# Graph layer pair on one core: tiles from slot 11, three dense buffer sets, four tile banks, a longer ring of sums

**Profiler page.** One profiled execution on the slowest core, in us unless ns is written; L12 is line 12 of the kernel. 1 busy time (PEld: TensorE's weight loads), 2 busy tenths in 40 slices (PEclk: granted clock), 3 DMA queues, 4 the chain that ended last, 5 costly groups with the idle time before them and its releaser, 6 DMA issues.

```text
span 1486.7 us, 42761 instructions
## 1 busy us (share of the span) xinstructions
PE 1253.3 (84%) x14234; PEld 870.0 (59%) x14234; DVE 1050.8 (71%) x4419; ACT 777.3 (52%) x2317; POOL 1047.0 (70%) x1089
## 2 busy tenths in 40 slices
PE   3562889888898898888988999989998998998974
PEld 2341556656565665666656657656675676666753
DVE  5971778879887587864875886877768677665443
ACT  7520746554646355554554565564556566555331
POOL 7776677777776777777766777777777777676740
PEclk9555899999999999999999999999999999999987
DMA  6459455555555655555433444434444343333420
GB/s 194 114 146 258 139 156 151 159 150 156 151 161 141 166 157 139 159 153 160 126 97 99 112 112 115 112 103 111 113 110 114 105 110 104 100 106 95 114 80 14
DMA packets 210299, 191.95 MB, mean 129 GB/s; under 512 B 25442, under 2 KB 172752, under 8 KB 210080
## 3 DMA queue, kind: packets, MB, share of 16 engines
q1 hardware_dynamic: 170706, 109.64, 26.2%
q0 software_dynamic: 34656, 71.04, 18.0%
q10 hardware_dynamic: 4718, 8.50, 2.0%
HBM read 182.69 MB, written 6.40 MB: 127 GB/s over the span
## 4 chain that ended last, share of the span: by engine, by line
PE 47%; DVE 16%; DMA 12%; issue 6%; ACT 5%; POOL 5%; SPq 5%; ACTq 2%; DVEq 1%
PE chunk_ps L1513 12%; DMA head_attr<-in_attr_dram 11%; PE tile_ps L1498 11%; POOL rows L710 5%; SPq L627 5%; DVE lanes L1003 4%; PE near_ps L1473 3%; PE dense_ps L1544 3%; PE dense_ps L1547 3%; PE near_ps L1485 3%; PE dense_ps L1557 3%; PE group_ps L1463 2%; ACT big L1290 2%; DVE big L1017 2%; PE group_ps L1453 2%
## 5 line engine op out<-in xcount | busy, mean ns | idle before, releaser
L710 POOL DMA_INDIRECT rows<-in_x_dram,src_s x1083 | 1045.9, 966 | 384.7 <-issue 311.8
L1498 PE MATMUL tile_ps<-keys,lanes 128*128 128x392 bf16 (+3 forms) x2100 | 404.9, 319 | 78.9 <-DVE big L1017 47.1
L1290 ACT ACTIVATE big<-tile_ps 128x294 f32 (+4 forms) x700 | 317.1, 467 | 209.3 <-PE tile_ps L1498 173.6
L1003 DVE TENSOR_SCALAR lanes<-ramp,lane_t,parts_t 128x128 bf16<-128x128 f16 x1440 | 377.6, 337 | 2.8 <-PE tile_ps L1498 2.7
L1265 ACT ACTIVATE weighted<-onehot,weight_s 128x32 f32<-128x32 f32 x1084 | 259.0, 310 | 186.9 <-DVE onehot L779 179.0
L1513 PE MATMUL chunk_ps<-big 128*64 128x128 f32 x4312 | 317.3, 283 | 0.3 <-issue 0.3
L1498 PEld LDWEIGHTS tile_ps<-keys,lanes 128*128 128x128 bf16 x2100 | 167.5, 99 | 253.5 <-issue 84.5
L1513 PEld LDWEIGHTS chunk_ps<-big 128*64 128x64 f32 x4312 | 230.4, 137 | 86.6 <-issue 86.6
L1027 DVE TENSOR_TENSOR area<-area,group_ps 128x128 f32 (+11 forms) x271 | 87.6, 323 | 246.5 <-PE group_ps L1463 243.8
L1274 ACT ACTIVATE staged<-near_ps 128x256 f32<-128x256 f32 (+1 forms) x271 | 113.4, 418 | 219.2 <-PE near_ps L1485 218.8
L1017 DVE TENSOR_TENSOR big<-big,tile_ps 128x98 f32 x458 | 150.9, 330 | 96.4 <-ACT big L1290 84.3
(11 more groups left out here) (180 smaller groups left out, 1065.7 us busy)
## 6 DMA issues: line engine op xcount, KB each, us to landing
attr_sb<-in_attr_dram SPq DMA_DIRECT2D x1048, 64.0 KB
head_attr<-in_attr_dram SPq DMA_DIRECT2D x120, 256.0 KB
rows<-in_x_dram,src_s POOLq DMA_INDIRECT x1083
out_dram<-x SPq DMA_DIRECT2D x32, 192.0 KB
attr_sb<-in_attr_dram SPq DMA_DIRECT2D x8, 256.0 KB
plane_i<-in_dst_dram ACTq DMA_DIRECT2D x1, 780.0 KB, 6.7
plane_i<-in_src_dram SPq DMA_DIRECT2D x1, 780.0 KB, 6.5
plane_w<-in_weight_dram ACTq DMA_DIRECT2D x1, 780.0 KB, 9.2
```

Source lines behind the costliest of these rows:

```text
L710: pool.indirect_dma_start(rows[:, i % ROWS_RING, c, :], None, x, bass.IndirectOffsetOnAxis(ap=src_s[:, i, c:c + 1], axis=0)).then_inc(gath ...
L1003: V.tensor_scalar(lanes[:, k % TILE_RING, r, :], ramp[:, 0:P], lane_t[:, g, s:s + 1], parts_t[:, r, g, s:s + 1], ALU.is_equal, ALU.mult)
L1290: S.activation(A[:, half_of[c], :, bass.ds(at + (node + skip), n - skip)], product[:, :, skip:n], ACT.Copy).then_inc(tile_copied, 1)
L1498: ins = T.matmul(tile_ps[v % TILE_BANKS][:, 0:n * BLOCKS], lanes[:, k % TILE_RING, r, :], keys[:, k % TILE_RING, node * BLOCKS:(node + n) ...
```

**Starting point.**

| | before |
|---|---|
| median of 3 runs | 1489.74 us |
| profiled execution / its span | 1488.46 / 1486.7 us |
| TensorE (PE) busy | 1253.3 us, 84% |
| VectorE (DVE) busy | 1050.8 us, 71% |
| ScalarE (ACT) busy | 777.3 us, 52% |
| GpSimd (POOL) busy | 1047.0 us, 70% |
| mean granted TensorE clock | 0.935 |

**Reference program.**

```python
h = x @ w                                           # layer 0
agg = segment_sum(edge_weight[:, None] * h[src], dst, N)
x = layernorm(x + relu(agg + b))
agg = segment_sum(edge_attr, dst, N)                # layer 1
h = relu(concatenate([x, agg], 1) @ W1.T + b1)      # hidden size 256
x = layernorm(x + h @ W2.T + b2)
```

**Patch.**

- 123 head groups instead of 120, so 268 slots instead of 271, and 492 tiles instead of 480. Tiles begin in slot 11 instead of 21, in one half of `A` first, at half the rate until slot 18. The assumed width of a tile falls from 23.8 to 22.5 nodes per full share.
- The setup steps are put in another order, some move from VectorE to ScalarE or TensorE, and each half of `A` is zeroed on its own.
- x is loaded by SyncE in 14 parts, five from slot 9, the rest from slot 20, and the first chunk's product waits for each part alone.
- Head attributes are issued ahead of the other attributes in a slot.
- The tiles have four PSUM banks; the dense part has one bank instead of two, with one of its products per slot, so a unit takes one slot more and a set takes a unit every six slots.
- Once the last chunk is done, a second set of dense buffers (in the space of `A`, with the tile banks) takes units too; the last unit keeps a third. Units are ordered by need. The ring of sums is four units long, not three.

```diff
-HEAD = 120
+HEAD = 123
-RS = 3 * SPAN
+RS = 4 * SPAN
-TILE_BANKS = 3
+TILE_BANKS = 4
+TILE_NODES = 22.5
-FIRST_TILES = 21
+FIRST_TILES = 11
+CHECKED_SLOT = 18
 LAST_TILES = 10
+X_LOAD = 7
+X_EARLY = 5
+X_SLOTS = (9, 20)
...
-                lane_left = min(lane_left, 1.2) + LANE_SHARE
-                if c is None:
+                lane_left = min(lane_left, 1.2) + (LANE_SHARE if i >= CHECKED_SLOT else 0.5 * LANE_SHARE)
+                if c is None and i >= X_SLOTS[1]:
...
-                elif c is not None and h < PAIRS and left >= PAIR_COST:
+                elif c is not None and h < min(PAIRS, pairs_loaded(i)) and left >= PAIR_COST:
...
-    order = sorted(range(UNITS), key=lambda u: (complete(u), u))
-    z_slot = {}
-    at = 0
-    for u in order:
-        z_slot[u] = at = max(at, complete(u))
-        at += 5 if u != order[-2] else 1
+    i, open_from = 0, [0, max(chunk_slot.values()) + 1]
+    while len(order) < UNITS - 1:
+        k = min(range(2), key=lambda k: open_from[k])
+        ready = [u for u in range(UNITS - 1) if u not in z_slot and complete(u) <= i]
+        soon = [u for u in range(UNITS) if u not in z_slot and last_for[u] is not None and complete(u) < i + 6]
+        pick = [u for u in ready if last_for[u] is not None] or [
+            u for u in ready if all(last_for[w] >= i + 6 for w in soon)]
+        if open_from[k] <= i and pick:
+            u = min(pick, key=lambda u: (last_for[u] or NS, complete(u)))
+            order.append(u)
+            z_slot[u], set_of[u], open_from[k] = i, k, i + 6
+        i += 1
+    z_slot[UNITS - 1], set_of[UNITS - 1] = max(i + 1, complete(UNITS - 1)), 2
...
-        buffers = (s1, x1, x1T, hT, x2, dense_ps)
+        buffers = (s1, x1, s1[:, :, :].rearrange("p c d -> p (c d)"), hT, x1, [dense_ps] * 5)
+        free = big[:, BLOCKS * D:BLOCKS * D + 6 * SPAN]
+        late_buffers = (*(free[:, SPAN * k:SPAN * (k + 1)].rearrange("p (c d) -> p c d", d=D) for k in range(2)),
+                        free[:, 2 * SPAN:3 * SPAN],
+                        free[:, 3 * SPAN:5 * SPAN].rearrange("p (k n) -> p k n", k=HALVES),
+                        free[:, 5 * SPAN:6 * SPAN].rearrange("p (c d) -> p c d", d=D), [*tile_ps, tile_ps[0]])
...
+            def load_x(k):
...
+                lo, hi = k * X_LOAD, min((k + 1) * X_LOAD, BLOCKS - 1)
+                sp.dma_start(x_res[:, lo:hi, :], x[lo * P:hi * P, :].rearrange("(h p) d -> p h d", p=P)
+                             ).then_inc(x_loaded, 16)
...
                     sp.wait_ge(near_ready, i + 1)
+                    a = attr_of(i)
+                    if a is not None and a + HEAD_ATTR_RING < HEAD:
+                        load_head_attr(a + HEAD_ATTR_RING)
...
                         load_attr(j)
-                    a = attr_of(i)
-                    if a is not None and a + HEAD_ATTR_RING < HEAD:
-                        load_head_attr(a + HEAD_ATTR_RING)
+                    if i in x_part_at:
+                        load_x(x_part_at[i])
...
-                if i == WIDE_SLOT + 2:
+                if i == 9:
+                    zero_half(1)
+                if i == X_SLOTS[1]:
                     act.wait_ge(temps_done, 1)
-                    for part in range(X_PARTS):
-                        lo, hi = (BLOCKS - 1) * part // X_PARTS, (BLOCKS - 1) * (part + 1) // X_PARTS
-                        S.dma_start(x_res[:, lo:hi, :], x[lo * P:hi * P, :].rearrange("(h p) d -> p h d", p=P)
-                                    ).then_inc(x_loaded, 16)
-                    S.dma_start(x_res[0:LAST_ROWS, BLOCKS - 1, :], x[(BLOCKS - 1) * P:N, :]).then_inc(x_loaded, 16)
...
+                    zero_half(0)
...
+            def hidden(u, k):
+
+                pe.wait_ge(x1T_copied, u.before + 1)
+                if not apart(u, k):
+                    if u.ps[2] is u.ps[3] and k == 1:
+                        pe.wait_ge(hT_ready, HALVES * u.before + 1)
+                    hidden_from_sums(u, k)
+                T.matmul(hidden_bank(u, k), w1_sb[:, 0, k * P:(k + 1) * P], u.x1T[:, 0:u.nb * P], start=False, stop=True
+                         ).then_inc(h_ready, 1)
...
-                if i - 3 in unit_at:
-                    hidden(unit(unit_at[i - 3]))
-                if i - 4 in unit_at:
-                    y(unit(unit_at[i - 4]))
+                for k in reversed(range(HALVES)):
+                    if i - 3 - k in unit_at:
+                        hidden(unit(unit_at[i - 3 - k]), k)
+                if i - 5 in unit_at:
+                    y(unit(unit_at[i - 5]))
```

More of the change, by code:

```diff
@@ L44 @@
 WIDE = 256
-FIRST_TILES = 21
+FIRST_TILES = 11
+CHECKED_SLOT = 18
 LAST_TILES = 10
-Unit = namedtuple("Unit", "before stored need first nb sums0 sums1 x s1 x1 x1T hT x2 ps own")
+X_LOAD = 7
+X_EARLY = 5
+X_SLOTS = (9, 20)
+Unit = namedtuple("Unit", "before through stored store need first nb sums0 sums1 x s1 x1 x1T hT x2 ps")
 def wait(engine, semaphore, count):
@@ L177, in build, with pairs_loaded @@
     LANE_SHARE = 3.0
+    X_PARTS = BLOCKS // X_LOAD
+    assert X_PARTS * X_LOAD == BLOCKS
+    x_part_at = {X_SLOTS[0] + k if k < X_EARLY else X_SLOTS[1] + k - X_EARLY: k for k in range(X_PARTS)}
+    def pairs_loaded(i):
+        return sum(X_LOAD for slot in x_part_at if slot <= i - 2) // 2
     LAST_SLOT = NS - LAST_TILES
@@ L197, in beside @@
             while FIRST_TILES <= i < LAST_SLOT:
-                for half in (1, 0):
-                    if filling[half] is None and low <= high:
-                        f = high if half else low
+                for half in (0, 1):
+                    if filling[half] is None and low <= high and (half or i > X_SLOTS[1]):
+                        f = low if half else high
                         filling[half], half_of[f], at[f] = f, half, chunk_first[f]
-                        low, high = (low, high - 1) if half else (low + 1, high)
-                open_ = [f for f in (filling[1], filling[0]) if f is not None and at[f] < chunk_first[f + 1]]
+                        low, high = (low + 1, high) if half else (low, high - 1)
+                open_ = [f for f in filling if f is not None and at[f] < chunk_first[f + 1]]
                 if open_ and lane_left >= lane_cost(at[open_[0]]) and left >= tile_cost(at[open_[0]]):
@@ L247, in build @@
     place_of_piece = [k for k, t in enumerate(tile_seq) for _ in pieces(t)]
-    place_of = {t: k for k, t in enumerate(tile_seq)}
+    first_of_half = {min(k for k, t in enumerate(tile_seq) if half_of[chunk_of[t]] == half): 2 - half for half in range(2)}
     merge_slot = {}
@@ L265, in complete, with latest @@
         return max(at + [i for i, k in merge_slot.items() if BOUND + k * RS < end]) + 1
-    order = sorted(range(UNITS), key=lambda u: (complete(u), u))
-    z_slot = {}
-    at = 0
-    for u in order:
-        z_slot[u] = at = max(at, complete(u))
-        at += 5 if u != order[-2] else 1
-    assert order[-1] == UNITS - 1
+    def latest(u):
+        return min((i - 5 for i in range(NS) if most(HEAD + i) + P > u * SPAN + RS), default=None
+                   ) if u * SPAN >= BOUND else None
+    last_for = {u: latest(u) for u in range(UNITS)}
+    order, z_slot, set_of = [], {}, {}
+    i, open_from = 0, [0, max(chunk_slot.values()) + 1]
[11 more added lines that the diff above has]
+    z_slot[UNITS - 1], set_of[UNITS - 1] = max(i + 1, complete(UNITS - 1)), 2
+    order.append(UNITS - 1)
+    used_through = {u: max((k + 1 for k, v in enumerate(order[:order.index(u)]) if set_of[v] == set_of[u]), default=0)
+                    for u in order}
     SLOTS_ALL = max(z_slot.values()) + 8
@@ L282, in zeroed_before @@
         n = sum(1 for u in zeroed if most(HEAD + i) + P > u * SPAN + RS)
-        assert all(z_slot[u] + 4 < i + 1 for u in zeroed[:n])
+        assert all(z_slot[u] + 5 < i + 1 for u in zeroed[:n])
         return n
@@ L474, in build @@
         base_spread = sem("base_spread")
+        laps_ready = sem("laps_ready")
+        laps_summed = sem("laps_summed")
+        head_src_ready = sem("head_src_ready")
+        head_dst_kept = sem("head_dst_kept")
+        chunk_base_kept = sem("chunk_base_kept")
         base_kept = sem("base_kept")
@@ L514, in build @@
         x2_ready = sem("x2_ready")
-        x2_stored = sem("x2_stored")
+        x2_stored = [sem(f"x2_stored{i}") for i in range(3)]
         wide_zeroed = sem("wide_zeroed")
@@ L533, in build, with x_loads_for @@
         X_LOADS = X_PARTS + 1
-        STORES = 16 * (UNITS + 1)
+        def x_loads_for(blocks):
+            k = -(-blocks // X_LOAD)
+            return k + 1 if k == X_PARTS else k
+        STORES = [16 * sum(1 for u in order if set_of[u] == k) for k in range(3)]
+        STORES[2] += 16
         by_tile = attr[0:FULL * GROUP, :].rearrange("(g c t s) d -> g c s t d", c=SLOTS, t=NEAR, s=SLOTS)
@@ L572, in unit, with hidden_bank, apart, wait_for_stores @@
             before = order.index(u)
[L573 to L576, removed]
-        def wide_unit_of(u, nb=UNIT):
```

(162 more changed lines are left out.)

115 lines of the change are left out of this document (61 added, 54 removed).

**After the run.** Change in run time: -4.1%.

The kernel after takes 1429.77 us (median of 4 runs, 1424.89 to 1431.76) beside 1490.49 us of the kernel before on the same chip: a ratio of 0.9586, 95% interval 0.9558 to 0.9614, 60.7 us less. Its profiled execution spans 1428.3 us, at a mean granted TensorE clock of 0.947. TensorE was busy for 1249.5 us (before 1253.3), VectorE 1050.1, ScalarE 766.4, GpSimd 1035.4.

A forecast was written before the change was run, and what follows sets the result against it. The prediction took GpSimd's gathers as the floor, setting the pace more than TensorE. It summed 1489.7 - 15 - 13 - 18 - 11 = 1432.7 us and predicted 1433 us, range 1409 to 1461.

The forecast's parts named there:

- gathers left out: In GpSimd's indirect loads: 123 head groups instead of 120 leave 12 gathers out, 12 x 1.25 = 15 us.
- the early stall: Early slots: ScalarE stands 16.2 us among x-load starts and GpSimd loses 13.3 us; loads on SyncE should end this, 13 us.
- GpSimd's later waits: Later slots: earlier tiles and the fourth bank take work and waits off; 18 of the remaining 60 us of waits go.
- the tail: Last dense units run in series; two buffer sets let them overlap, 11 us counted of about 17 us per unit.
- GpSimd sets the pace more than TensorE: Whole kernel: GpSimd's 1,083 indirect loads and issue gaps take 1,357.7 us; only 72.9 us of its idle time are buffer waits.
- The gathers are a floor: GpSimd's loads at 1.25 us each, 1,357.7 us together, bound the time, so the change can win in three places.
- The other side: Early slots: VectorE cannot take tiles, x parts delay edge loads, longer dense units hold slots up; about 1500 us, slower 0.03.

**Why the prediction was right, and where its reasons were not.**

**The outcome.** The prediction was 1433 us and the kernel took 1429.77. The four terms of the sum (gathers left out, the early stall, GpSimd's later waits, the tail), 15, 13, 18 and 11 us, can be set beside 10.7, 12.4, 27.1 and 8.2 us in the profiled executions: two came out smaller and one larger, so that the total came so close is in part luck. The main cause: before the change TensorE was held up, in the tiles by the lack of a free PSUM bank and once by a stall among the x loads, and GpSimd stood behind it with a full ring; the change takes those waits away. With three banks put back the kernel took 1457.83 us, 28.1 us more, and TensorE's waits for a bank rose from 25.1 to 59.9 us, GpSimd's for TensorE from 30.6 to 70.4. With the x loads put back on ScalarE's queue in one go it took 1447.07 us, 17.3 us more, with a 32.0 us stall of ScalarE. With 120 head groups it took 1446.22 us, 16.5 more, and with the tiles from slot 21 on 1436.6 us, 6.8 more, which is not clear of the spread. These prices overlap (their sum, 68.7 us, without the tail, exceeds the 60.7 us of the whole), since most of them act through the same ring and its slack. No run puts back the order of the head attributes, the longer ring of sums or the order of the setup, so their shares are open.

**"GpSimd sets the pace more than TensorE": wrong as it was put.** This was the first step of the prediction. Before the change GpSimd waited 71.9 us for TensorE, while TensorE waited 11.4 us for gathered rows: the pace was TensorE's, with its waits. The chain of work that ended last agrees: GpSimd has 5% of it before and 0% after, TensorE 47 and 45%. This is read from the traces; no run made the gathers fewer in the kernel before. The gathers are a floor, but one that the change first had to bring into reach. After it the two are close to level: with a quarter of the gathers left out the time fell by 16.1 us only, and GpSimd then waited 401.9 us for TensorE; with a third of the tile products left out it fell by 7.8 us, and GpSimd had 14.0 us of waits for TensorE left. With both left out it fell by 30.0 us.

**12 gathers fewer, at 1.25 us each, 15 us: the size roughly held, the account is mixed.** GpSimd's loads and gaps fell by 10.7 us. With 120 head groups the kernel took 16.5 us more, and its last gather started 20.0 us later, but TensorE's waits for head attributes also rose from 28.3 to 65.7 us, so it is not shown that the gathers alone cost this.

**The early stall of ScalarE among its starts of the x loads, 13 us: right.** GpSimd's loss from 60 to 215 us went from 13.3 to 0.9 us, and the run with the loads put back cost 17.3 us, with 18.9 us of GpSimd waiting at that place. The Trainium skill (Trainium Kernel Development and Optimization, Key Constraints) says that DMAs issued from SyncE, ScalarE and GpSimd all run on the same 16 DMA engines, so that issuing from several of them "only saves the sequencer's issue time". No run here shows the sharing; the issue time is the point here, since the 32.0 us were lost on an engine that also copies every tile.

**The later waits of GpSimd, 18 us: too small, and not parted.** Outside that stretch GpSimd's waits fell by 27.1 us (39.5 in all less 12.4). The prediction named the fourth bank beside the early tiles and gave no price to either; with three banks again the kernel lost 28.1 us, with the tiles from slot 21 on again 6.8. The rows that pointed to the bank were at hand: TensorE's 47.1 us of waits for the add that frees a bank, and 13.6 us for the copy.

**What the prediction did not see: the keys.** TensorE's wait for a tile's keys rose from 15.5 to 41.5 us. It is no exchange for the bank waits, since it stays at 38.5 us with three banks. Part of it has a visible source: the change lets a unit's two norms write one buffer, so the first norm of a unit now waits for the store of an earlier one. VectorE's waits for stores are 36.7 us in 12 waits; before there were none:

```profile
DVE deviation L1177 <- DMA out_dram<-x: 36.7, 12, 5.7
```

The chain of the kernel after, from 955 to 985 us (start us, us, what), shows one of them on the path:

```profile
964.59 0.26 PE near_ps L1610 x8
964.87 0.53 SPq L696
...
967.17 4.89 DMA out_dram<-x
972.08 0.19 DVE deviation L1177
972.56 0.60 DVE x L1181 x2
...
974.31 0.44 DVE lanes L1103 x2
...
975.00 0.25 DVE keys L1106
975.29 1.41 PE tile_ps L1623 x3
```

The store is started only behind a slot's attribute loads on SyncE (the SPq rows) and lands at 972.06 us; then VectorE norms, adds and only after that makes lanes and keys, and TensorE, which waited 6.5 us for them, goes on. The Trainium skill (PSUM — Partial Sum Buffer, Engine vs sequencer instructions) calls VectorE's queue strict FIFO; the trace agrees, the keys stand behind the norm that waits. But the store waits can be only a part of it. With the tiles from slot 21 on, the waits for keys were 26.4 us although those for stores were 38.8; and 15.2 of the 36.7 us lie behind 1200 us, where the keys cost 1.6 us. No run took these store waits away, so how much of the 36.7 us the time would give back is open, and so is how much of the rise of the key waits they explain.

**The tail, 11 us: 8.2 us.** From the start of the last gather to the end the span went from 55.2 to 47.0 us. No run put the second dense set alone back, and with it in place the same stretch measured 40.5 us with 120 head groups, so the 8.2 us are not the price of that set alone. The reading behind the 11 us was also off: the row of the chain before at 1457.61 us is a unit's addition of the first layer, not of the second, and sums are added once more at 1443.18 us. Those of the second layer stand at 1440.15, 1454.45 and 1471.97 us, 14.3 and 17.5 us apart, near the 17 us that the prediction took.

**The other side.** The slower case, in which VectorE cannot take tiles early and the x parts delay the edge loads so that the slots stand, did not come: from 60 to 215 us GpSimd lost 0.9 us for want of a place in the ring. One of its steps was real all the same. TensorE's waits for head attributes rose from 11.3 to 21.2 us in that stretch, and with the x loads back on ScalarE's queue they were 1.1 us over the whole span instead of 28.3, where ScalarE's stall may also have given the loads time. GpSimd's 0.9 us say that its ring took this delay up.

**What to carry to other kernels.**

When an engine shows issue gaps that fill its time, ask also who waits for whom: while an engine waits for its ring's consumer it does not set the pace, however full it is otherwise. A row that tells of 60 us of waits for a free bank is where one more bank pays: here 28.1 us came of it, about half of the row. Once engines stand level, making one of them lighter gave 16.1 or 7.8 us here, both together 30.0; and before a third limit is known, expect little. Moving loads to another queue moves their delay too: look at what shares that queue, and look at what a merged buffer makes an in-order engine wait for.

**What the runs showed of the hardware.**

A start of a 448 KB load (the last of the 14 is 384 KB) took SyncE 1.52 us in the median (0.39 to 2.01), and from ScalarE's queue, 14 in a row, 1.82 us (0.40 to 3.99): the starts themselves, not only the transfers, occupy the issuing engine. Before the change the four starts of larger loads took ScalarE 0.86 to 8.14 us each, and the start of a last load of 42 KB behind them 7.96 us, so the length of a start did not follow the size of its own load. With a third of the tile products left out, the granted TensorE clock fell from 0.947 to 0.920 in the mean and other work took longer: chunk products were busy for 338.0 us instead of 328.9.
